# A bitonic sort on VectorE: signs changed by TensorE's turns, turns copied by banks, and the first 128 columns finished ahead

**Profiler page.** How to read it: one execution, slowest core, us unless ns; L and a number is a source line. 1 busy time by engine, 2 the same in 40 slices (tenths; PEclk the granted TensorE clock), 3 DMA queues, 4 the chain that set the end, 5 groups by cost and what they waited for, 6 DMA issues and landing times. The chain is left out here.

```text
span 2397.1 us, 38652 instructions
## 1 busy us (share of the span) xinstructions
PE 1681.5 (70%) x8046; PEld 1259.4 (53%) x8046; DVE 1756.0 (73%) x4645; ACT 1393.3 (58%) x4627; POOL 1309.4 (55%) x1245
## 2 busy tenths in 40 slices
PE   3899961115676777777767888766641999999965
PEld 2455531012454555555445555533541999999854
DVE  6988899985588888899867777677860555555468
ACT  2555553322687887879786878796430444444344
POOL 2333310006777777777777777770575555555521
PEclk9999985557678777767888989888555999999988
DMA  6333320005456565564746555541970333333354
GB/s 206 132 124 138 135 88 0 0 29 173 141 153 203 165 201 165 165 196 138 221 136 180 151 159 154 163 115 37 259 102 18 104 106 106 103 105 106 95 176 153
DMA packets 167253, 317.72 MB, mean 133 GB/s; under 512 B 34358, under 2 KB 102627, under 8 KB 167089
## 3 DMA queue, kind: packets, MB, share of 16 engines
q1 hardware_dynamic: 104654, 166.68, 20.9%
q0 software_dynamic: 54176, 140.57, 20.7%
q10 hardware_dynamic: 8256, 8.68, 2.0%
HBM read 248.17 MB, written 67.65 MB: 132 GB/s over the span
## 5 line engine op out<-in xcount | busy, mean ns | idle before, releaser
L934 POOL DMA_INDIRECT big<-feat_d,pair_idx x832 | 815.3, 980 | 265.7 <-issue 188.9
L961 ACT ACTIVATE big<-big 128x64 f32<-128x64 f32 x3328 | 800.5, 333 | 0.9
L1057 PE MATMUL wide<-big 128*128 128x260 f32 x1664 | 606.5, 488 | 152.8 <-DVE big L1367 113.7
L1057 PEld LDWEIGHTS wide<-big 128*128 128x128 f32 x1664 | 332.8, 231 | 249.9 <-issue 210.6
L1367 DVE TENSOR_TENSOR big<-big,wide 128x260 f32 x832 | 350.9, 422 | 119.1 <-PE wide L1057 52.5
L1348 DVE TENSOR_TENSOR big<-wide,pair_rel 128x128 f32<-128x128 f32 x832 | 233.6, 282 | 0.0
L296 ACT ACTIVATE big<-big 128x896 f32<-128x896 f32 (+2 forms) x153 | 136.9, 895 | 161.4 <-DVE big L522 147.6
L2051 PEld LDWEIGHTS p_h<-xT,w_sb 128*128 128x128 f32 x1808 | 220.4, 193 | 5.7
L2051 PE MATMUL p_h<-xT,w_sb 128*128 128x128 f32 x1808 | 220.8, 276 | 0.0
L268 POOL TENSOR_SCALAR xn<-X,mean,rstd 128x256 f32<-128x256 f32 x49 | 101.8, 2078 | 210.4 <-PE p_t L600 177.8
L2062 PE MATMUL p_o<-w_sb,hT 128*128 128x256 f32 x904 | 213.9, 379 | 1.1 <-DVE w_sb L2000 1.1
(11 more groups left out here) (329 smaller groups left out, 2675.9 us busy)
## 6 DMA issues: line engine op xcount, KB each, us to landing
big<-code_d SPq DMA_DIRECT2D x52, 512.0 KB
kv_d<-big SPq DMA_DIRECT2D x49, 512.0 KB, 2.6
X<-kv_d SPq DMA_DIRECT2D x12, 2048.0 KB, 13.0
big<-in_L_ffn_w_dram SPq DMA_DIRECT2D x32, 512.0 KB
b_sb<-in_L_ffn_b_dram SPq DMA_DIRECT2D x113, 128.0 KB, 3.0
big<-feat_d,pair_idx POOLq DMA_INDIRECT x832
big<-moe_d SPq DMA_DIRECT2D x7, 1792.0 KB, 9.9
feat_d<-feat_sb SPq DMA_DIRECT2D x49, 130.0 KB, 2.7
```

Of the source, the lines that this page charges most:

```text
L934: nc.gpsimd.indirect_dma_start(out=rows[:, n // SB % RB, n % SB, :], out_offset=None, in_=m["feat_d"], in_offset=bass.IndirectOffsetOnAxis ...
L961: ins = nc.scalar.activation(rows[:, b, s, cols], rows[:, b, s, cols], ACT.Copy, scale=rows[:, b, s, HF + h:HF + h + 1])
L1057: nc.tensor.matmul(sums[s % RING][:, 0:HF + H], onehot[:, s // GP % 2, s % GP, :], rows[:, b, s, :], start=True, stop=True).then_inc(summe ...
```

**Old kernel.**

| | us |
|---|---|
| median of 3 runs | 2411.05 (2404.05 to 2411.13) |
| the profiled execution | 2398.86 |
| its span, first to last instruction | 2397.1 |
| VectorE busy | 1756.0 (73%) |
| TensorE busy | 1681.5 (70%), mean granted clock 0.816 |
| ScalarE busy | 1393.3 (58%) |
| GpSimd busy | 1309.4 (55%) |

**Reference program.**

```python
feats   = einsum('nf,hfo->hno', xn, W)
z       = s_self[:, src] + s_neigh[:, dst]
e       = where(z > 0, z, 0.2 * z) * edge_weight
alpha   = softmax of e over the edges of one src node
out     = segment_sum(alpha[:, None] * feats[dst], src)
x       = x + relu(out + bias) + mix(xn)
x       = x + experts(layernorm(x))
```

**Modification.**

- `keys_over` for a turned turn: in place of a transpose by the identity TensorE multiplies each block with a diagonal of plus and minus ones (`signs`, ten of them; which one a block takes is `signs_of`), so the keys come out turned and with their signs changed. VectorE's `sign` for k from 8 on is gone. GpSimd makes the diagonals once, with 32 small operations between the keys' making and its first tile.
- Turns by banks: TensorE signals after four blocks (`k_first`, `w_first`) and again after seven; VectorE and ScalarE copy 512 columns, then the rest.
- In `rest`, the swap that follows a turn (`straight`) takes the weights from PSUM: ScalarE's copy out of `p_kv` is at the same time the copy that the swap needs, and the predicated copy reads `p_kv[1]`. The copy back to the buffer is gone there.
- The last seven swaps (`final`) move to `edge_stream`, behind the barrier, 896 columns wide as 128 and 768. The first 128 columns go first: all seven swaps of their keys, then a small table for the first 64 pairs (`first_passes`, `first_code`, `first_dst`, `first_pick`), mixed with the seven swaps of their weights; TensorE makes `first_chunk` and `first_idx`, ScalarE copies 64 columns of `pair_idx`, and GpSimd's first 64 gathers wait only for that (`f_copied`). The other 768 columns' swaps and the whole table come behind.

```diff
+    plan, final = plan[:-7], plan[-7:]
+    m["final"] = [(j, at) for _, _, j, at, *_ in final]
...
     rest = plan[at:]
+    looped = plan[at][-1]["turn"]
+    straight = {n["swap"]: arg >= 7 for kind, k, arg, buf, late, without, n in rest
+                if kind == "swap" and n["turn"] > looped and arg in (6, k - 1)}
...
+            pool.wait_ge(key_made, 2)
+            for n in range(6):
+                v = "p (g b a c) -> p g b a c"
+                to, of = (t.rearrange(v, b=2, a=2, c=1 << n) for t in (signs[:, n, :], ident[:]))
+                for b in range(2):
+                    for part in range(2):
+                        nc.gpsimd.tensor_scalar(to[:, :, b, part, :], of[:, :, b, part, :], -1.0 if b != part else 1.0, None,
+                                                ALU.mult).then_inc(signs_made, 1)
...
+        def turned_weights(act, to, via, turns, width, tail, done):
+            width = WHOLE if tail else width
+            act.wait_ge(w_first, turns)
+            nc.scalar.activation(to[:, 0:512], via[:, 0:512], ACT.Copy)
+            act.wait_ge(w_turned, turns)
+            ins = nc.scalar.activation(to[:, 512:width], via[:, 512:width], ACT.Copy)
...
+                dve.wait_ge(k_first, n["turn"] + 1)
+                nc.vector.tensor_copy(to[:, 0:512], p_turn[:, 0:512])
                 dve.wait_ge(k_turned, n["turn"] + 1)
-                ins = nc.vector.tensor_copy(to[:, 0:width], p_turn[:, 0:width])
+                ins = nc.vector.tensor_copy(to[:, 512:width], p_turn[:, 512:width])
...
+                if n["swap"] in straight:
+                    w1 = p_kv[1]
...
-                    sign(entry)
+                    if entry[1] < 8:
+                        sign(entry)
...
+            def flip_signed(entry, blocks):
+                for q in blocks:
+                    by = signs_of(k, q)
+                    if q * P < WHOLE:
+                        last = nc.tensor.matmul(p_turn[:, q * P:(q + 1) * P], key[:, buf, q * P:(q + 1) * P], by, start=True, stop=True)
...
-                flip(entry, key, p_turn, 0, range(7)).then_inc(k_turned, 1)
+                if entry[2]:
+                    pe.wait_ge(signs_made, 32)
+                    flip_signed(entry, range(4)).then_inc(k_first, 1)
+                    flip_signed(entry, range(4, 7)).then_inc(k_turned, 1)
+                else:
+                    flip(entry, key, p_turn, 0, range(4)).then_inc(k_first, 1)
+                    flip(entry, key, p_turn, 0, range(4, 7)).then_inc(k_turned, 1)
...
-            pool.wait_ge(pair_copied, 1)
+            pool.wait_ge(f_copied, 1)
             for n in range(PAIRS):
+                if n == F:
+                    pool.wait_ge(pair_copied, 1)
...
+            def lead_swap(n):
+                bit, at = m["final"][n]
+                dve.wait_ge(lead_copied, n + 1)
+                dve.wait_ge(lead_masked, n + 1)
+                if n:
+                    dve.wait_ge(lead_weights, n)
+                swap_weights(bit, at, LEAD, lead_mask(n), lead_weights)
...
+            for n, (bit, at) in enumerate(m["final"]):
+                if n:
+                    dve.wait_ge(lead_keys, n)
+                swap_keys(bit, at, LEAD, lead_mask(n), lead_masked, lead_keys)
...
+            for n in range(3):
+                lead_swap(n)
+            dve.wait_ge(f_chunk, 1)
+            nc.vector.tensor_scalar(first_pick, first_chunk, place_f[:, 0:1], None, ALU.is_equal).then_inc(f_pick, 1)
+            for n in range(3, 7):
+                lead_swap(n)
+            for n in range(7):
+                rest_swap(n)
```

More of the change, by code:

```diff
@@ L173, in nodes_and_sort @@
     m["sorted_in"] = buf
+    plan, final = plan[:-7], plan[-7:]
+    assert all(kind == "swap" for kind, *_ in final)
+    m["final"] = [(j, at) for _, _, j, at, *_ in final]
     GROUPS = NT // GT
@@ L302, in weights_back @@
                 return
-            to = wgt[:, 1 - buf, :]
-            act.wait_ge(w_turned, n["turn"] + 1)
-            width = live(k, True) if arg else WHOLE
-            ins = nc.scalar.activation(to[:, 0:width], via[:, 0:width], ACT.Copy)
-            if not arg and not without:
-                ins = nc.scalar.activation(to[0:LATE, WHOLE:WIDE], via[0:LATE, WHOLE:WIDE], ACT.Copy)
-            ins.then_inc(w_back, 1)
+            turned_weights(act, wgt[:, 1 - buf, :], via, n["turn"] + 1, live(k, True), not arg and not without, w_back)
         @block.scalar
@@ L371, in _ @@
                 copy_weights(act, entry)
-                weights_back(act, entry, p_kv[1])
+            assert rest[-1][0] == "turn"
+            weights_back(act, rest[-1], p_kv[1])
         @block.vector
@@ L566, in _, with signs_of @@
             pe.wait_ge(weights_done, 1)
+            def signs_of(k, q):
+                if k <= 13:
+                    return signs[:, 9 if k == 11 and q == 6 else k - 8, :]
+                if k == 14:
+                    return signs[:, 6 + q % 2, :]
+                return signs[:, 8, :] if q in {15: (1, 2, 5), 16: (2, 3, 4, 5), LOG: (0, 1, 2, 3)}[k] else ident[:]
+            def flip_signed(entry, blocks):
+                kind, k, _, buf, late, without, n = entry
+                for q in blocks:
+                    by = signs_of(k, q)
+                    if q * P < WHOLE:
+                        last = nc.tensor.matmul(p_turn[:, q * P:(q + 1) * P], key[:, buf, q * P:(q + 1) * P], by, start=True, stop=True)
+                    elif not without:
+                        last = nc.tensor.matmul(p_turn[:, q * P:q * P + LATE], key[0:LATE, late, WHOLE:WIDE], by[0:LATE, 0:LATE],
+                                                start=True, stop=True)
+                return last
             def flip(entry, data, out, base, blocks):
@@ L982, in step, with copy_lead @@
                     exponents(k + 1, 1 - b)
+            def copy_lead(n):
+                _, at = m["final"][n]
+                if n:
+                    act.wait_ge(lead_weights, n)
+                nc.scalar.activation(m["wgt"][:, 1 - at, 0:P], m["wgt"][:, at, 0:P], ACT.Copy).then_inc(lead_copied, 1)
+            for n in range(4):
+                copy_lead(n)
+            act.wait_ge(f_idx, 1)
+            nc.scalar.activation(pair_idx[:, 0:F], first_idx, ACT.Copy).then_inc(f_copied, 1)
+            for n in range(4, 7):
+                copy_lead(n)
+            for n, (_, at) in enumerate(m["final"]):
+                if n:
+                    act.wait_ge(rest_weights, n)
+                nc.scalar.activation(m["wgt"][:, 1 - at, P:CH], m["wgt"][:, at, P:CH], ACT.Copy).then_inc(rest_copied, 1)
             act.wait_ge(chunk_done, 1)
@@ L1143, in _ @@
             pe.wait_ge(prep_made, 3)
+            pe.wait_ge(f_passes, 1)
+            nc.tensor.matmul(first_chunk, ones_b, first_passes, start=True, stop=True).then_inc(f_chunk, 1)
+            pe.wait_ge(f_code, 1)
+            pe.wait_ge(f_pick, 1)
+            nc.tensor.matmul(first_idx, first_dst, first_pick, start=True, stop=True).then_inc(f_idx, 1)
             for b in range(2):
@@ new lines, in swap_weights @@
+            def swap_weights(bit, at, cols, mk, swapped):
+                width = cols.stop - cols.start
+                pairs = "p (g two c) -> p g two c"
+                nc.vector.copy_predicated(
+                    m["wgt"][:, 1 - at, cols].rearrange(pairs, two=2, c=1 << bit),
+                    folded(mk, bit).bitcast(U32).unsqueeze(2).to_broadcast([P, width >> (bit + 1), 2, 1 << bit]),
+                    m["wgt"][:, at, cols].rearrange(pairs, two=2, c=1 << bit)[:, :, ::-1, :]).then_inc(swapped, 1)
```

87 lines of the change are left out of this document (68 added, 19 removed).

**Predicted.** GpSimd's 832 gathers were taken to set the pace from 546 us on, so an earlier first gather moves the end. Terms summed to -14.6 us, 2384.3 profiled; with runs' median 12 us higher, forecast 2396 us, range 2383 to 2408.

**Outcome.** The edit saved 0.88% of the run time.

The changed kernel takes 2385.58 us in the median of five runs (2380.34 to 2390.75), against 2409.09 us (2398.58 to 2411.13, five runs) for the kernel before beside it. The ratio is 0.9912, with a 95% interval of 0.9884 to 0.994: 21 us less by the ratio, 23.5 between the medians. A second set, among the experiments, gave 0.9921 (0.9903 to 0.994). The profiled execution took 2384.39 us with a span of 2382.6 us, so the two profiled executions lie 14.5 us apart, where the sum of terms had said 14.6.

What follows compares the result with a forecast made beforehand.

Steps and rivals of the forecast that it cites:

- Lead columns: From the last weights' copy back to the first gather: 34.3 us before, shortened by 24.4 us, within 2 us.
- Gathers beside swaps and tables: First gathers slowed beside VectorE's swaps of 768 columns (6.2 us) and its tables (2.6 us): together +8.8 us.
- full shift: Rival: GpSimd's gathers get between VectorE's operations almost unhindered, -23 us, 2388 us; chance 0.15.
- Signed turns in the loop: Six turns, k = 8 to 13, by signed products on a full TensorE: +2.5 us, ends 0 and +4.2.
- Late turns: Nine turns after the loop: 1.1 us less at k = 14 to 16 each, 0.3 at 13, signed turns 0; sum -3.5.
- Masks: GpSimd's 32 small operations slow VectorE's steps before the first tile: 0.2 us at each of 10, +2 us.
- VectorE's chain: VectorE's longer work before the tables, first batch begun 7 us earlier: 0 while its two waits for gathers cover it.
- VectorE keeps half: Rival: VectorE bounds the blocks once GpSimd runs ahead, so only its 7 us shift arrives, 2404 us; chance 0.14.
- starved gathers: Rival: hardly a gather gets out before swaps and tables end, VectorE's operations pay too: +16 us, 2427; chance 0.05.
- Four times a transpose: Rival: signed products cost four times a transpose, in the loop and four late turns: +3.6 us, 2415; chance 0.04.

Runs made afterwards that it cites:

- held gathers: The changed kernel with one wait more: GpSimd issues no gather before the seventh swap of the 768 columns is done; ratio to before 0.9997, 2399.0 us.
- the run with the longer chain: The changed kernel with 16 chained multiplications on VectorE between its last swap and its tables; ratio to the kernel before 0.9936, 2384.4 us.

**Why the prediction was right, and where its steps were not.**

The direction, the mechanism and the time (2396 within 2383 to 2408, measured 2385.6) were right. The forecast lies 10 us above the median, since I added the profiled execution's 12 us below the median to a sum that matched; the runs of before spread over 12 us, and the changed kernel's profiled execution was no longer low. That the sum of -14.6 met the measured -14.5 is luck: its terms were off by 0.1 to 3.6 us each, in both directions.

- *Lead columns, -24.4.* Measured -24.5, by the same links, with two small misses in it: I had priced no wait for the bias row in the kernel before, though 2.87 of its 34.3 us were that, and the 0.4 us by which banks were to end the last copy sooner did not come. The held gathers show that the start is carried to the end, the run with the lead columns alone that nothing else in the change gains.
- *Gathers beside swaps and tables, +8.8.* Measured +5.2. The step that failed is the price of a gather beside VectorE. Beside the rest's swaps I took a pitch of 1.95 us and 6.2 us in all; it is 1.6, and eleven gathers lose 4.1. Beside the tables I took 2.6 us, and the first eight gathers there, from 544.49 to 555.27, lose 0.8. The 1.95 came from the two gathers of the earlier trace rows at 558.42 and 560.34, and beside them ran operations twice as long as a swap's 0.55, on a single partition:

```profile
559.14 1.01 DVE L1253 TENSOR_TENSOR big<-big 1x831 f32<-1x831 f32 x1
560.18 1.01 DVE L1254 TENSOR_TENSOR big<-big 1x832 f32<-1x832 f32 x1
```

So it isn't true either, as I wrote for the full shift, that nothing but operations of 128 partitions stretches a gather. The lower end, 5, was nearly exact. With the +3.6 that it was too dear, the rest of my sum was too kind by as much.
- *Signed turns in the loop, +2.5.* Measured +5.1, over my upper end of 4.2, and 5.2 between the starts of the keys' copy with and without them. The product's price was right (twelve records cost 0.68 us more than six transposes at 2.4 GHz, 4.1 for six turns), but I let VectorE's lighter load pay part. That step failed: with TensorE at 195.5 of 200 us nothing pays. The last microsecond is no more than single traces differ by. From the first tile to this copy the five traces with signed products in the loop take 301.9 to 303.0 us, the six with VectorE's signs and copies by banks 296.7 to 298.8, 4.4 less in the mean.
- *Late turns, -3.5.* Measured -2.6 in the late stretch (-2.4 with the last copies), but out of three others, each by its own run: banks -3.7, single copy -3.3, signed products +4.1. The step that failed is "between -0.3 and +0.3 each" for the signed turns. I had set the 1.3 us of TensorE against the sign operation and the banks together, and had given the banks no gain of their own there. At k = 17 I wrote that the key operations start where they did; they start 4.05 us after TensorE's first product (483.47 to 487.52), where before it was 3.40 (480.13 to 483.53, the 0.46 after the sign of the earlier trace rows), because the second bank came 1.3 us after the first and not 1.0. Without the products each signed turn would have kept the banks' gain. The turned-back turns gained 0.88 us at k = 14, where I forecast 1.1, and my four parts make 3.6, not 3.5.
- *Masks, +2.* Measured +0.5 in the first profile and -0.1 in the second (first tile at 37.23). The first tile starts at 37.2 to 37.9 us in five traces with all masks and at 37.0 to 37.8 in seven with none, so they cost nothing that the starts can tell. They are done at 32.3 us, 5.5 ahead of the first tile. The step that failed is the 0.2 us at each of ten of them.
- *VectorE's chain, 0.* Right, though less was in hand than I thought: the first block's first operation (L1457) came 4.1 us earlier where 7 was forecast, and the reserve before gather 65 was 8.1 us, as the run with the longer chain shows by using it up.

Of the signs that I had named ahead, two missed narrowly: the first gather at 525.1 (521 to 525), and the late turned-back turns, 3.9 us at k = 14 and 15 and 4.3 at k = 16 where none was to be above 3.8.

Of the rivals, the full shift would have had no stretch beside the swaps: there were 5.2 us. "VectorE keeps half" falls by the run with the longer chain, "starved gathers" by eleven gathers between 526.7 and 544.4 and by the held gathers, which are slower and not equal. "Four times a transpose" falls by 1.50 against 0.82 us: the four-fold of the Trainium skill (TensorE: Matmul & The Clock Gate, Terms) is 1.8-fold in these rows.

**What to carry to other kernels.**

Find the engine whose pace sets a long stretch and ask what its first instruction hangs on; finishing 128 columns of 896 ahead moved 24 us, while better turns in the stretch before moved 3. Work given to the engine that is full costs its whole duration, whatever it saves elsewhere, and a term that comes out as zero from two large ones should be tried with only one of them. Before a difference of 0.5% is explained, look for an operation in another part of the program whose cost hangs on how it lies in time against another engine's.

**What the runs showed of the hardware that was not expected.**

A gather on GpSimd that meets one VectorE multiplication of 128x512 out of SBUF takes about 0.43 us more, but a gather that meets a row of them at 1.1 us apart can take 2.0 us more (0.946 to 2.96), though VectorE's additions from PSUM stand between them; with the multiplications three slots apart (2.6 to 4.6 us from start to start) none took more than 1.5 us. The Trainium skill (SBUF — State Buffer, Who interferes with whom) has a VectorE instruction with two SBUF inputs contend with a GpSimd instruction that reads SBUF, and calls the shared pair of ports an exclusive lock. A gather reads its indices from SBUF, so the trace agrees that the two contend. One multiplication lasts 0.67 us, so the 2.0 us are more than one such hold; what keeps the gather between them is open. Seven swaps of 768 columns, each of three comparisons or extremes of 0.55 us and a predicated copy of 1.00, stretch the gathers only to 1.1 to 1.5 us. Beside operations of 1.01 us on one partition two gathers took 1.61 and 1.68 us, so it does not need 128 partitions.
